# One column of each chunk fetched by one-hot products on TensorE in a graph network's max passes

## The diff under test

Of each chunk except those of the first pair and the 5 last columns, one column is no longer gathered by GpSimd. Its rows are picked on TensorE out of a copy of the messages in SBUF. The copy is the float32 message split into three bf16 parts whose sum is the message (`hi_part`, `ml_parts`), made by ScalarE and VectorE at the start of each pass (`split_messages`). SyncE loads the 128 source numbers of the column, broadcast to 125 partitions; VectorE turns them into 25 one-hot matrices of 125 x 128 (`one_hots_of`, five bf16 operations), each for 4 of the 100 nodes that a partition holds. TensorE sums 25 x 3 products of 125x128 with 125x384 in one PSUM bank (`gather_columns`), and VectorE takes the right one of the 4 nodes by a 0/1 weight and two additions. The one-hots are for the chunk after the one in work. Since bank 6 and 7 are taken, `own_term` is gone: the root products are made in the message stages beside the message products. Some small tiles move into the arena.

```diff
+PEC = (1, 1)
+PM = 4
+PG = TILES // PM
+TB = 5
+NB = PG // TB
+MAGIC4 = 50331648.0
...
+        hi_part = arena[0:NP, HI0:MSG_END].bitcast(BF16).rearrange("p (t d) -> p t d", t=TILES)
+        ml_parts = arena[0:NP, ML0:HI0].bitcast(BF16).rearrange("p (t m d) -> p t m d", t=TILES, m=2)
...
-        POOLU = [U, ROWU]
+        HWC = [0, 1]
+        POOLU = [U - HWC[b] - PEC[b] for b in range(2)]
...
+        def pe_columns(i, b):
+
+            return 0 if isinstance(i, int) and not 0 < i < CLOOPS else PEC[b]
+
+        def columns_before(k, i, b):
+
+            return (k - 1) * PALL + (i - 1) * PCOLS + (PEC[0] if b else 0)
+
+        def chunk_after(i, b):
+
+            return (i, 1) if b == 0 and not (isinstance(i, int) and i == CLOOPS) else (i + 1, 0)
+
+        def pool_columns(i, b, u):
+
+            return u if u < U else U - HWC[b] - pe_columns(i, b)
...
+            def load_tiles(k, i, b):
+
+                if pe_columns(i, b):
+                    if k == 2 or not (isinstance(i, int) and i < 2):
+                        sp.wait_ge(s_ptile, (columns_before(k, i, b) - 1) * 2)
+                    sp.sem_inc(s_spgo, 1)
+                    at = PEC[0] if b else 0
+                    sp.dma_start(srcbc[b][:, :], src_pe[bass.ds(i, 1), at * P:(at + PEC[b]) * P]
+                                 .to_broadcast([NP, PEC[b] * P])).then_inc(s_psrc[b], 16)
...
             def load(k, c, i, b, u, col):
                 load_indices(k, c, i, b, u, col)
+                load_tiles(k, *chunk_after(i, b))
                 load_edges(k, c, i, b, u)
                 if b:
...
-                for n in range(min(u, POOLU[b])):
+                for n in range(pool_columns(i, b, u)):
...
-            def own_term(k, g):
-
-                if k == 1:
-                    for t in range(GT):
-                        normed_tile(0, g, t, s_src[1])
-                else:
-                    nc.scalar.copy(nodeA[0][:, :, :], group_of(OWN, g)).then_inc(s_src[k], 1)
-                act.wait_ge(s_tX, (k - 1) * GROUPS + (g + 1))
-                nc.scalar.copy(featA[0][0:D, :], wide(6)).then_inc(s_eX, 1)
-                act.wait_ge(s_mX, (k - 1) * GROUPS + (g + 1))
-                act.sem_inc(s_actgo, 1)
-                nc.scalar.copy(group_of(OWN, g), narrow(7)).then_inc(s_fX, 1)
...
+            def split_messages(k):
+
+                act.wait_ge(s_pe[k], GROUPS + 2)
+                if k == 2:
+                    act.wait_ge(s_pmm, PALL)
+                for n in range(LB + 2):
+                    if n < LB:
+                        at = slice(n * LT, (n + 1) * LT)
+                        nc.scalar.copy(hi_part[:, at, :], R[:, at, :]).then_inc(s_hi, 1)
+                    if n >= 2:
+                        at = slice((n - 2) * LT, (n - 1) * LT)
+                        act.wait_ge(s_r2, LB * k + n - 1)
+                        nc.scalar.copy(ml_parts[:, at, 1, :], sq[n % 2]).then_inc(s_low, 1)
...
-                pairs(act, pair, lambda g: own_term(k, g))
+                pairs(act, pair)
...
-                act.wait_ge(s_c, g * 2 + 2)
-                nc.scalar.copy(group_of(OWN, g), nodeA[s % 2][:, :, :]).then_inc(s_keep, 1)
                 act.wait_ge(s_tA[2], g + 3)
                 nc.scalar.copy(featA[s % 2][0:D, :], wide(s % 2)).then_inc(s_eA[2], 1)
                 act.wait_ge(s_pm[2], g + 3)
                 act.sem_inc(s_actgo, 1)
+                nc.scalar.copy(group_of(OWN, g), narrow(6 + s % 2))
                 nc.scalar.copy(group_of(R, g), narrow(4 + s % 2)).then_inc(s_pe[2], 1)
...
+                per_node(6 + s % 2, featA[s % 2], Wmo[k][:, D:2 * D])
                 per_node(4 + s % 2, featA[s % 2], Wmo[k][0:D, 0:D], s_pm[k])
...
+            def gather_columns(k, i, b):
+
+                if pe_columns(i, b):
+                    at = columns_before(k, i, b)
+                    to = acc[b][:, 0:PM * D]
+                    pe.wait_ge(s_low, LB * (k + 1))
+                    for j in range(NB):
+                        pe.wait_ge(s_poh, at * NB + (j + 1))
+                        for r in range(TB):
+                            g = j * TB + r
+                            rows = slice(g * PM, (g + 1) * PM)
+                            for m, of in enumerate((hi_part[:, rows, :], ml_parts[:, rows, 0, :], ml_parts[:, rows, 1, :])):
+                                last = nc.tensor.matmul(to, one_hot[b][j][:, r, :], of, start=g == 0 and m == 0,
+                                                        stop=g == PG - 1 and m == 2)
+                    last.then_inc(s_pmm, 1)
...
+                def products(c, i, b, u, col):
+                    edge_products(k, c, i, b, u)
+                    gather_columns(k, *chunk_after(i, b))
+                chunks(pe, products)
...
+            def picks():
+
+                dve.wait_ge(s_pick, 16)
+                link(copy(pick_f[:, :], pick_i[:, :]))
+                link(ts(pick_u[:, :], pick_f[:, :], -1.5, MAGIC4, ALU.add, ALU.add))
+                link(ts(pick_u[:, :], pick_u[:, :], -MAGIC4, None, ALU.add))
+                link(tt(pick_f[:, :], pick_f[:, :], pick_u[:, :], ALU.subtract))
+                link(tt(pick[:, :, :], ramp[:, 0:PM].unsqueeze(1).to_broadcast([P, CLOOPS * 2, PM]),
+                        pick_f[:, :].unsqueeze(2).to_broadcast([P, CLOOPS * 2, PM]), ALU.is_equal))
+
+            def split_messages(k):
+
+                for n in range(LB):
+                    at = slice(n * LT, (n + 1) * LT)
+                    rest = sq[n % 2]
+                    if n >= 2:
+                        dve.wait_ge(s_low, LB * k + n - 1)
+                    dve.wait_ge(s_hi, LB * k + n + 1)
+                    tt(rest, R[:, at, :], hi_part[:, at, :], ALU.subtract).then_inc(s_r1, 1)
+                    if n == 0:
+                        dve.wait_ge(s_tab, TABLE_DONE * k)
+                    dve.wait_ge(s_r1, LB * k + n + 1)
+                    copy(ml_parts[:, at, 0, :], rest).then_inc(s_mid, 1)
+                    dve.wait_ge(s_mid, LB * k + n + 1)
+                    tt(rest, rest, ml_parts[:, at, 0, :], ALU.subtract).then_inc(s_r2, 1)
+
+            def one_hots_of(k, i, b):
+
+                if pe_columns(i, b):
+                    at = columns_before(k, i, b)
+                    dve.wait_ge(s_psrc[b], (i - 1) * 16 + (k - 1) * (16 * (CLOOPS - 1)) + 16)
+                    ts(four_u[:, :], srcbc[b][:, :], -1.5, MAGIC4, ALU.add, ALU.add).then_inc(s_ptile, 1)
+                    dve.wait_ge(s_ptile, at * 2 + 1)
+                    ts(four_b[:, :], four_u[:, :], tile_base[:, 0:1], 1.0, ALU.add, ALU.add).then_inc(s_ptile, 1)
+                    dve.wait_ge(s_ptile, at * 2 + 2)
+                    if not (isinstance(at, int) and at < 2):
+                        dve.wait_ge(s_pmm, at - 1)
+                    for j in range(NB):
+                        tt(one_hot[b][j].rearrange("p g (h e) -> p g h e", e=2),
+                           ramp_p[0:NP, j * TB * PM * 2:(j + 1) * TB * PM * 2]
+                           .rearrange("p (g m e) -> p g m e", m=PM, e=2)[:, :, 0:1, :].to_broadcast([NP, TB, P // 2, 2]),
+                           four_b[:, :].rearrange("p (h e) -> p h e", e=2).unsqueeze(1)
+                           .to_broadcast([NP, TB, P // 2, 2]), ALU.is_equal).then_inc(s_poh, 1)
+
             def chain(k, c, i, b, u, col):
 
-                dve.wait_ge(s_gath[k][b], i * (16 * POOLU[b]) + 16 * min(u, POOLU[b]))
+                one_hots_of(k, *chunk_after(i, b))
+                dve.wait_ge(s_gath[k][b], gathered_before(i, b) + 16 * pool_columns(i, b, u))
                 if b:
                     for done in (s_rowS, s_rowA):
                         for h in range(RH):
                             dve.wait_ge(done[h], ROWS16 * ((k - 1) * CLOOPS + i + 1))
+                if pe_columns(i, b):
+                    at = columns_before(k, i, b)
+                    dve.wait_ge(s_pmm, at + 1)
+                    tt(picked[:, :, :], acc[b][:, 0:PM * D].rearrange("p (m d) -> p m d", m=PM),
+                       pick[:, bass.ds(i * 2 + b, 1), :].rearrange("p a m -> p (a m)").unsqueeze(2)
+                       .to_broadcast([P, PM, D]), ALU.mult).then_inc(s_pput, 1)
+                    dve.wait_ge(s_pput, at * 3 + 1)
+                    tt(picked[:, 0:2, :], picked[:, 0:2, :], picked[:, 2:4, :], ALU.add).then_inc(s_pput, 1)
+                    dve.wait_ge(s_pput, at * 3 + 2)
+                    dve.wait_ge(s_wrote[b], CHUNKS16[b] * (k - 1) + i * 16)
+                    tt(gbuf[b][:, POOLU[b], :], picked[:, 0, :], picked[:, 1, :], ALU.add).then_inc(s_pput, 1)
+                    dve.wait_ge(s_pput, at * 3 + 3)
...
+                copy(group_of(OWN, g), narrow(6 + s % 2))
                 copy(group_of(R, g), narrow(4 + s % 2)).then_inc(s_pe[1], 1)
```

More of the change, by code:

```diff
@@ L96, in gnn_kernel @@
         X = XA[0:NP, :].rearrange("p (t d) -> p t d", t=TILES)
-        arena = sb("arena", [P, GROUPS * GCOLS + TILES * SW])
+        ML0 = TILES * D
```

(104 more changed lines are left out.)

22 lines of the change are left out of this document (10 added, 12 removed).

## The computation

```python
h = relu(layernorm(x))
mean = segment_sum(h[src], dst, N) / maximum(degree, 1)[:, None]
g = mean @ Wl.T + bl + h @ Wr.T
x = x + relu(batch_norm(g) * gamma + beta)

def conv(X, W_msg, W_edge, W_root, b):
    msg = X[src] @ W_msg + edge_attr @ W_edge          # 400000 x 96
    agg = segment_max(msg, dst, N)                     # 0 where a node has no edge
    return agg + X @ W_root + b
h = relu(layernorm(x))
c1 = leaky_relu(conv(h, W1_msg, W1_edge, W1_root, b1))
c2 = leaky_relu(conv(c1, W2_msg, W2_edge, W2_root, b2))
out = x + c2
```

## Where the time went without the edit

| what | value |
|---|---|
| time before, median of 3 (range) | 10844.43 us (10842.19 to 10845.24) |
| the profiled execution: its own time, and its span | 10828.5 us, 10826.8 us |
| granted TensorE clock, mean over the span | 0.695 |
| PE busy | 4382.5 us (40%) |
| DVE (VectorE) busy | 5348.1 us (49%) |
| ACT (ScalarE) busy | 2060.8 us (19%) |
| POOL (GpSimd) busy | 6856.5 us (63%) |

### One profiled run, no edit

One profiled execution on the slowest core, in us unless ns is written; L12 is line 12 of the kernel. 1 busy time (PEld: TensorE's weight loads), 2 busy tenths in 40 slices (PEclk: granted clock), 3 DMA queues, 4 the chain that ended last, 5 costly groups with the idle time before them and its releaser, 6 DMA issues.

```text
span 10826.8 us, 171173 instructions
## 1 busy us (share of the span) xinstructions
PE 4382.5 (40%) x33427; PEld 3313.4 (31%) x33427; DVE 5348.1 (49%) x11325; ACT 2060.8 (19%) x3131; POOL 6856.5 (63%) x6728
## 2 busy tenths in 40 slices
PE   4999999996322222222222223322222222222220
PEld 4999999994211111111111112111111111111110
DVE  7999999993433333333333333333333333333333
ACT  5777777773200000000000000000000000000000
POOL 3333333330477777777777777777777777777776
PEclk9999999997656666666666565566666656666665
DMA  1000000001233333333333332333333333333332
GB/s 38 12 12 13 12 12 12 13 13 38 70 98 91 94 92 92 94 91 99 92 94 94 91 99 78 85 94 91 98 87 98 92 94 94 91 99 93 93 94 79
DMA packets 385907, 792.42 MB, mean 73 GB/s; under 512 B 191418, under 2 KB 208768, under 8 KB 352208
## 3 DMA queue, kind: packets, MB, share of 16 engines
q0 software_dynamic: 214208, 332.02, 14.7%
q10 hardware_dynamic: 54368, 310.44, 7.7%
q1 hardware_dynamic: 117290, 149.49, 4.6%
HBM read 464.95 MB, written 327.92 MB: 73 GB/s over the span
## 4 chain that ended last, share of the span: by engine, by line
PE 24%; POOL 21%; ACTq 20%; issue 15%; DVE 10%; DMA 7%; ACT 1%; DVEq 1%; SPq 0%; POOLq 0%
POOL lower L603 21%; ACTq L438 15%; PE psum L861 14%; PE psum L852 7%; DVE lower L1206 6%; ACTq L434 5%; DMA states<-lower 4%; DMA lower<-table,idx 2%; DVE lower L1198 2%; PE psum L822 1%; PE psum L816 1%; POOL lower L612 1%; DMA lower<-states,lidx 0%; PE psum L911 0%; DMA arena<-in_dst 0%
## 5 line engine op out<-in xcount | busy, mean ns | idle before, releaser
L603 POOL DMA_INDIRECT lower<-table,idx x6120 | 5781.5, 945 | 2231.7 <-issue 1881.3
L939 PE MATMUL psum<-We,lower 128*128 128x384 f32 x3124 | 1624.4, 691 | 4102.7 <-DVE lower L1198 4090.5
L1198 DVE TENSOR_TENSOR lower<-lower,psum 128x384 f32<-128x384 f32 x1564 | 748.7, 547 | 4724.1 <-DMA lower<-table,idx 4724.0
L939 PEld LDWEIGHTS psum<-We,lower 128*128 128x128 f32 x3124 | 848.1, 282 | 4854.2 <-DVE lower L1198 4230.1
L1206 DVE SCALAR_TENSOR_TENSOR lower<-lower,mask 128x96 f32<-128x96 f32 x5988 | 1922.5, 321 | 211.0
L592 POOL DMA_INDIRECT sums_dram<-total,sidx x123 | 301.2, 2449 | 1460.6 <-ACT total L694 1446.3
L1127 DVE TENSOR_TENSOR lower<-ramp_p,p_of 128x4096 bf16<-128x4096 bf16 x492 | 1126.0, 2289 | 64.9 <-PE psum L852 44.2
L852 PE MATMUL psum<-lower 128*128 128x100 bf16 x15744 | 1051.7, 208 | 11.7 <-DVE lower L1127 8.9
L852 PEld LDWEIGHTS psum<-lower 128*128 128x128 bf16 x15744 | 936.5, 98 | 84.3 <-issue 5.5
L861 PE MATMUL psum<-arena 125*128 125x289 bf16 x6200 | 941.3, 288 | 0.0
L702 ACT ACTIVATE mask<-same 128x24 f32 (+1 forms) x262 | 44.3, 216 | 4671.6 <-DVE carry L1210 4615.2
(11 more groups left out here) (194 smaller groups left out, 2348.3 us busy)
## 6 DMA issues: line engine op xcount, KB each, us to landing
states<-lower ACTq DMA_DIRECT2D x260, 1152.0 KB, 4.6
lower<-table SPq DMA_DIRECT2D x8320, 0.4 KB
lower<-table ACTq DMA_DIRECT2D x8320, 0.4 KB
lower<-in_ea_main SPq DMA_DIRECT2D x260, 384.0 KB, 5.7
lower<-table,idx POOLq DMA_INDIRECT x6120
XA<-in_x SPq DMA_DIRECT2D x10, 840.0 KB
table<-arena SPq DMA_DIRECT2D x12, 672.0 KB
nodebc<-nodes_dram SPq DMA_DIRECT2D x123, 64.0 KB, 3.1
```

Source lines behind the costliest of these rows:

```text
L603: pool.indirect_dma_start(out=gbuf[b][:, n, :], out_offset=None, in_=table[:, :], in_offset=bass.IndirectOffsetOnAxis(ap=idx[b][:, n:n + 1 ...
L939: nc.tensor.matmul(bank[q][:, 0:4 * D], ea_q[b][:, q, :], We[k][:, :], start=True, stop=True).then_inc(s_q[k], 1)
L1198: tt(rows, rows, bank[q][:, 0:n * D], ALU.add).then_inc(s_qadd[k], 1)
```

## Expected

GpSimd's gathers bound the max passes at 58.8 us per pair; then a two-pair store and row-fetch loop would, at 58.1. Gain 0.7 x 130 = 90 us, less some 15 for root products: 10770 us, range 10650 to 10940.

## Timing with the edit

Slower: a run takes 1.4% more time than it did.

The changed kernel took 10998.34 us, median of 4 runs (10981.01 to 11003.44), against 10844.83 us (10842.19 to 10847.28) for the kernel before: ratio 1.0139, 95% interval 1.0121 to 1.0156. That is 154 us slower, where 10770 us was predicted; the interval leaves no doubt of the direction. The profiled execution has a span of 10996.5 us (before: 10826.8 us).

What follows compares the result with a forecast made beforehand.

Steps and rivals of the forecast that it cites:

- gathers spared in the max passes: GpSimd, max passes: one gather off each chunk, 58.8 to 56.3 us, at best 2.5 us less per pair.
- the second loop is 58.4 us until a buffer comes free: Max passes: last gather's issue through VectorE, store, 128 row fetches and next store takes 58.4 us; this loop then takes over.
- 44 intervals between gathers: GpSimd's part of the two-pair loop: 44 intervals of 1.25 us, 55.0 us of the 115.0 us.
- about 1.3 us for the three picking operations: VectorE, max passes: three new operations after the gather wait add about 1.3 us to the two-pair loop.
- 1.2 us of stall per pair from the one-hots: Max passes: VectorE's one-hot operations stall GpSimd's gathers 1.2 us per pair, half showing in the loop: 58.1 us.
- a slow side, about 11000 us: Max passes: one-hots hold GpSimd up fully, 59.9 us per pair, about 11000 us; chance of slower overall 0.27.
- 75 products take about 15 to 20 us and fit: TensorE, max passes: 75 products per chunk take 15 to about 20 us, plus 6 of edge products, within 28.
- some 15 us for the root products in the message stages: Message stages: making the root products there costs some 15 us of the gain.
- the splitting of the messages: Start of the passes: messages are split during the first gathers and cost nearly nothing.

## Looking back

### Why the prediction was wrong

The forecast was 74 us faster, 10770 us, with gathers spared in the max passes and little lost elsewhere. The kernel became 154 us slower. The profiled spans (169.7 us apart) divide like this, with the kernel before that makes one gather less per chunk and adds nothing as the middle step:

| stretch | one gather less alone | all the rest of the change | total |
|---|---|---|---|
| up to the end of the first pair | +1.0 | +65.6 | +66.6 |
| first max pass, 64 pairs | -37.8 | +101.7 | +63.9 |
| between the passes | -2.7 | +7.2 | +4.6 |
| second max pass, 64 pairs | -35.2 | +69.3 | +34.1 |
| end | 0.0 | +0.4 | +0.4 |

**The main cause.** The max passes are bound by a loop over two pairs, and the change made that loop longer. It runs from a pair's last gather through VectorE's work on the chunk, its store, the 128 single-row fetches of the next pair and the store behind them, which frees the buffer for the next gather. It was already level with GpSimd's gathers: 47 gathers made 58.75 us, the loop allowed 58.7 us. So removing gathers could gain only a little: with one gather less per chunk and nothing in its place, the pair took 58.28 us instead of 58.78 and the kernel 10752.98 us instead of 10834.25 (the kernel before, timed beside it), 81 us less, where GpSimd was spared 325 us (260 gathers of 1.25). The change then made that loop 3.1 us longer than in that kernel (64.5 against 61.4 us), of which half shows in each pair: 59.97 us. Over 128 pairs half of 3.1 us makes 198 us; the two passes lost 171 us to all the rest of the change, as they also got something back (the root products, below). With the row fetches cut to half and everything else of the change in place, the pair took 56.60 us and the kernel 10592.0 us (one run). Between the two profiled executions GpSimd's idle time and the kernel's span fell by the same 406 us.

**Forecast: the second loop is 58.4 us until a buffer comes free.** The forecast knew of this loop and added it up for the changed kernel as 58.4 us, 0.3 of issue, 1.3 for the picking operations and 44 intervals between gathers (55.0 us): 115.0 us for two pairs, 57.5 per pair. This is the sum that failed. Measured, it was 64.5 + 55.0 = 119.5 us, 59.8 per pair: the loop of the kernel before was 1.2 us longer than read, and the last gather of a pair landed 3.4 us later in the changed kernel. The mechanism was right, and two of its terms were too small. Two rows of the chain were taken for the two ends of the loop, and neither was. The gather at 5000.31 is the last but one of its pair (the last is at 5001.56), and 5058.67 is the end that the chain gives to a store, after which it shows a gather that had not waited for the store at all. Measured where GpSimd does wait (with one gather less and nothing added), a store's buffer is free for a gather 6.1 us after its issue, not 3.3. The loop was 59.9 us. The kernel before showed that such a loop bound, in a stretch where it is a little longer: in the first 25 pairs of a pass, where ScalarE also makes root products in this loop, its pairs took 59.6 us instead of 58.8, and GpSimd paused once in each. One such pause in the kernel before:

```profile
3340.05 0.94 POOL L603 DMA_INDIRECT lower<-table,idx  x1 [0.30 <-issue]
3342.17 0.94 POOL L603 DMA_INDIRECT lower<-table,idx  x1 [1.17 <-issue]
```

**Forecast: about 1.3 us for the three picking operations.** These are VectorE's operations that take the right node out of the product, behind its wait for the gathers. Right: they took 1.5 us of the loop, and with them moved ahead of that wait 83 us came back.

**Left out: how fast the last gather lands.** It was taken as fixed. VectorE started 3.4 us after that gather's issue in the kernel before, 5.0 us with one gather less and nothing added, and 6.8 us in the changed kernel. With fewer gathers in a pair, the last one goes out closer behind the 1152 KB store of the other buffer and the 384 KB load of edge features that SyncE issues beside it. It went out 4.8 us behind the store in the kernel before (5055.40 to 5060.22), and 2.8 us behind it in the changed kernel (4974.84 to 4977.67). In other pairs of the changed kernel that was anything from 0.4 us ahead of the store to 3.6 us behind it. With half of the row fetches and everything else of the change in place, it went out 12 us behind the store, and VectorE started after 3.2 us. The Trainium skill (DMA: Bandwidth & Descriptors, "Issuing engines are not separate DMA queues") says that DMAs from all issuing engines run on the same 16 DMA engines and interleave; these numbers agree with that. The distance to the store alone does not decide it. In an early pair of the kernel before, a gather 2.6 us behind the store, but 4.8 us behind the edge load, was picked up by VectorE after 3.6 us (lines below). With one gather less, the late pairs had that gather 2.7 us behind the store and 2.3 us behind the load, and it took 5.1 us on average. How the delay divides between the two transfers was not tried.

```profile
3156.05 0.36 SPq L455 DMA_DIRECT2D lower<-in_ea_main  x1
...
3158.20 0.39 ACTq L707 DMA_DIRECT2D states<-lower  x1
...
3160.83 0.94 POOL L603 DMA_INDIRECT lower<-table,idx  x1 [0.30 <-issue]
...
3164.45 1.95 DVE L1198 TENSOR_TENSOR lower<-lower,psum 128x384 f32<-128x384 f32 x4 [18.07 <-DMA lower<-table,idx]
```

Of the further 1.8 us of the changed kernel, the broadcast loads of the source numbers are a part: cut to one row they gave back 69 us. What the rest is stays open.

**Forecast: 1.2 us of stall per pair from the one-hots.** The forecast feared that VectorE's ten one-hot operations per pair hold up GpSimd's gathers beside them. That was the wrong worry. In 61 pairs of the first pass 143 of the distances between gathers were stretched a little, 20 us together, 0.3 us per pair, and about three quarters of them stood beside one-hot operations; the gathers' mean rose from 945 to 956 ns. The forecast had started from the indirect DMAs of the first stage. Their 2449 ns, beside bf16 operations of 2289 ns each, did not carry over to operations of 489 ns. The Trainium skill (GPSIMD Engine Reference, "Specifications") says that GpSimd's SBUF interfaces are shared with VectorE, with contention when a VectorE instruction has two SBUF inputs; the trace agrees in kind, and puts it at 0.3 us here. The forecast also named a slow side, about 11000 us, if every one-hot operation held GpSimd up for its whole length. That number came out by luck: its cause did not occur.

**Forecast: 75 products take about 15 to 20 us and fit.** These are TensorE's products that pick one column. Right: 15.24 us for a column, with the clock at 0.50 in the first 5 us and 0.94 after (windows of the changed kernel). It was off the path: with all of the added work and all 47 gathers as well, a pair took 60.91 us, and the loop of 64.1 us with 46 intervals gives 60.8.

```profile
5025.00:5030.00 5.00, 4.67 (x15) 2.26 (x16) 1.88 (x5) 0.00 (x0) 3.78 (x5) 0.50 0.20 40
5030.00:5041.00 11.00, 10.57 (x61) 5.99 (x59) 0.00 (x0) 0.00 (x0) 5.38 (x6) 0.94 0.49 146
```

**Forecast: some 15 us for the root products in the message stages.** The forecast gave no working for this term. They cost some 62 of the 66 us up to the end of the first pair: a group took 4.15 us instead of 1.42, as there were twice as many products and the granted clock stayed at 0.50 instead of 1.00. Without the root products the clock was 0.98 in the same stretch, the first pair ended 62 us earlier and the kernel took 64 us less. The other 4 us are the copies and the splitting of the messages, which the forecast rightly put at nearly nothing. In the second message stage VectorE waits for gathered states (98 us in the changed kernel, 99 before); it and what else lies between the passes cost 4.6 us. The move also gave something back that the forecast did not count. In the first 25 pairs of a pass the kernel before makes the root products inside the loop, and its pairs took 59.6 instead of 58.8 us. That is some 20 us per pass, an estimate from these two numbers; the numbers of the two passes in the table have it in them.

### What to carry to other kernels

A loop that is level with the bounding engine leaves no idle time to see, so before counting on that engine's spared time, take the loop's length between two points where an engine really waits for it, or from a stretch where it shows as a pause; the cheapest test is to leave the work out with nothing in its place. Count a loop over double buffers over as many turns as it spans, and allow for transfers that will meet once their distance changes. An operation that moves out of idle time into a stage bound by its engine has to be priced at that stage's clock, and the clock can change with it.

### What the hardware showed that was not expected

- TensorE, busy 30.00 of 30 us with f32 products of 97x125 by 97x96 and of 96x125 by 96x96 (147 in all, transposes among them), was granted half clock (1.2 GHz) throughout; with the 97-row ones left out it was granted 0.50 up to 2770 us and 0.98 in the 30 us after, and a group fell from 4.15 to 1.51 us. The Trainium skill (TensorE: Matmul & The Clock Gate, "What's actually happening") says that the gate follows how busy TensorE has been and gives 2.4 GHz when it is. Here the stage with the busier TensorE (30.00 of 30 us against 28.59 in the kernel before) had the lower clock, so busy time in the profile does not by itself tell the clock. What about these products does it was not tried.
- A store of 1152 KB, issued right behind the row fetches and beside the edge load, held its buffer for 5.4 to 7.0 us from its issue to the next gather in pairs 28 to 62 of the six kernels in which GpSimd waited for it; the median from issue to landing in the page of the changed kernel is 4.4 us.
- A bf16 comparison of 640 elements took 489 ns, against 360 ns by the rate of the 4096-element one (2289 ns). Five of them in a row took 2.10 us, about 0.42 us each.
